# Turning the rows of 128-row expert tiles on TensorE, and other queues and engines for loads and casts

### What is the reference?

```python
h = x_rotated @ W_in + b_in                   # 4096 tokens x 256
probs = softmax(t @ W_gate + b_gate)          # 8 experts, top 2, shares normalized
mid = relu(einsum('nd,edh->neh', t, W1) + b1)   # D = 256, F = 1024
eout = einsum('neh,ehd->ned', mid, W2) + b2
moe_out = einsum('ne,ned->nd', route, eout)
out = x + (moe_out @ W_out + b_out)
```

### What does the change do?

In the units, TensorE turns the gathered rows (`turn_unit`, four transpositions a unit, within the first layer of the step before) and ScalarE copies them out of PSUM (`copy_rows`); the bounce and VectorE's transposition are left to the big tiles. VectorE makes the high part of the units' middle values. GpSimd's gathers for the units wait for the turning instead of the bounce. SyncE issues the later weight loads, in place of ScalarE.

```diff
--- before.py
+++ after.py
@@ -295,7 +295,6 @@
         s_mp = sem("mid_product")
         s_mf = sem("mid_relu")
         s_mh, s_mq = sem("mid_high"), sem("mid_split")
-        s_uh = sem("unit_mid_high")
         s_yp, s_ys = sem("y_product"), sem("y_ready")
         s_sc = [sem(f"rows_scattered{i}") for i in range(2)]
 
@@ -363,6 +362,10 @@
 
             return 16 * (H * ((a + 1) // 2 - 1) + halves(a))
 
+        def turned(v):
+
+            return 1 if v == 1 else v - NBIG + 2
+
         def cols(v):
 
             return TS if v < NBIG else P
@@ -429,15 +432,14 @@
                 sp.wait_ge(s_g[a % 2], rows_done(a))
                 if a >= 4:
                     sp.wait_ge(s_br[a % 2], 64 * (a // 2 - 1))
-                n = halves(a)
-                rows = rowbuf[a % 2 * TS:a % 2 * TS + n * P, :]
-                sp.dma_start(rows.rearrange("(h p) d -> p h d", h=n), gx[:, a % 2, 0:n]).then_inc(s_bw[a % 2], 16)
+                rows = rowbuf[a % 2 * TS:(a % 2 + 1) * TS, :]
+                sp.dma_start(rows.rearrange("(h p) d -> p h d", h=H), gx[:, a % 2]).then_inc(s_bw[a % 2], 16)
                 sp.wait_ge(s_bw[a % 2], 16 * (a // 2))
                 if a >= 4:
-                    sp.wait_ge(s_xv, last_step(a - 2) - 1)
+                    sp.wait_ge(s_xv, a - 3)
                 for q in range(4):
-                    sp.dma_start(gq[32 * q:32 * (q + 1), a % 2, 0:4 * n],
-                                 rows.rearrange("(j i) (q c) -> q i j c", j=4 * n, q=4)[q]).then_inc(s_br[a % 2], 16)
+                    sp.dma_start(gq[32 * q:32 * (q + 1), a % 2],
+                                 rows.rearrange("(j i) (q c) -> q i j c", j=4 * H, q=4)[q]).then_inc(s_br[a % 2], 16)
 
             def load_residual(q):
 
@@ -466,8 +468,13 @@
             load_w1(1)
             load_w2(1)
             for a in range(NTILE):
-                if a + 2 < NTILE:
+                if a + 2 < NBIG:
                     bounce(a + 2)
+                j = rank_of(a) + 2
+                if a < NBIG and phase(a) == 1 and j < E:
+                    load_w1(j)
+                if a < NBIG and phase(a) == 2 and j < E:
+                    load_w2(j)
                 if NBIG + 1 <= a < NBIG + NS // 2 - 1:
                     load_residual(a - NBIG - 1)
             for q in range(NS // 2 - 2, NS // 2):
@@ -588,8 +595,8 @@
                     if a == 0:
                         pool.wait_ge(s_r0p, 1)
                     else:
-                        if a == 1:
-                            pool.wait_ge(s_xp, 1)
+                        if a == 1 or a >= NBIG:
+                            pool.wait_ge(s_xp, turned(last_step(a)))
                         else:
                             pool.wait_ge(s_bw[a % 2], 16 * (a // 2))
                     gather(a + 2)
@@ -649,18 +656,6 @@
                 act.wait_ge(s_s, j + 1)
                 raw, high, _, scale = quarter(j, i)
                 s.activation(high, raw, ACT.Copy, scale=scale).then_inc(s_wh, 1)
-
-            def load_w1(j):
-                e = act.value_load(order_i[0:1, j:j + 1], min_val=0, max_val=E - 1)
-                act.wait_ge(s_wl, 4 * j - 2)
-                act.dma_start(raw1[:], W1[bass.ds(e, 1)].rearrange("e (p k) f -> p (e k) f", p=P)).then_inc(s_w1, 16)
-
-            def load_w2(j):
-                e = act.value_load(order_i[0:1, j:j + 1], min_val=0, max_val=E - 1)
-                act.wait_ge(s_wl, 4 * j)
-                act.dma_start(raw2[:], W2[bass.ds(e, 1)].rearrange("e (k p) f -> p (e k) f", p=P)).then_inc(s_w2, 16)
-                act.dma_start(b2b[:, j, :], b2[bass.ds(e, 1), :].rearrange("e d -> (e d)").partition_broadcast(P)
-                              ).then_inc(s_w2, 16)
 
             def copy_logits(g):
                 act.wait_ge(s_lgp, g + 1)
@@ -696,16 +691,15 @@
             s.activation(xsr[:, 0, 0:KD].rearrange("p m t -> p (m t)"), XB[0][:].bitcast(f16)[:, 0:KD * TS], ACT.Copy
                          ).then_inc(s_r0h, 1)
 
-            def copy_rows():
-
-                act.wait_ge(s_xp, 1)
-                s.activation(xsr[:, 1].rearrange("p m t -> p (m t)"), XB[1][:].bitcast(f16)[:, 0:2 * KD * TS], ACT.Copy
-                             ).then_inc(s_xc, 1)
-
-            def cast_mid(v, b):
-
-                act.wait_ge(s_mf, v * 4 + b + 1)
-                s.activation(mid_at(v, 0, b), midf[:, b, 0:2 * P], ACT.Copy).then_inc(s_uh, 1)
+            def copy_rows(v):
+
+                act.wait_ge(s_xp, turned(v))
+                a, half = place(v)
+                n = cols(v)
+                rows = slice(0, TS) if half is None else slice(half * P, (half + 1) * P)
+                s.activation(xsr[:, a % 2, :, rows],
+                             XB[v % 2][:].bitcast(f16)[:, 0:2 * KD * n].rearrange("p (m t) -> p m t", m=2 * KD),
+                             ACT.Copy).then_inc(s_xc, 1)
 
             def step(v):
                 r = act.value_load(tile_e[0:1, v:v + 1], min_val=0, max_val=E - 1)
@@ -722,12 +716,8 @@
                                          bias=b1p[:, bass.ds(r, 1), f:f + 1].rearrange("p e c -> p (e c)"),
                                          scale=cbits[:, 0, 1, bass.ds(r, 1)].bitcast(f32))
                     m.then_inc(s_mf, 1)
-                    if b == 1 and v == 0:
-                        copy_rows()
-                    if v >= NBIG and b:
-                        cast_mid(v, b - 1)
-                if v >= NBIG:
-                    cast_mid(v, 3)
+                    if b == 1 and (v == 0 or NBIG <= v + 1 < NSTEP):
+                        copy_rows(v + 1)
                 if v < NBIG and j + 1 < E:
                     if phase(v) == 0:
                         w1_squares(j + 1)
@@ -735,10 +725,6 @@
                     if 0 < phase(v) < 3:
                         for i in range(2):
                             piece(j + 1, 2 * (phase(v) - 1) + i)
-                    if phase(v) == 1 and j + 2 < E:
-                        load_w1(j + 2)
-                    if phase(v) == 2 and j + 2 < E:
-                        load_w2(j + 2)
 
             for v in range(NSTEP):
                 step(v)
@@ -1095,19 +1081,14 @@
                     ranks[a + 2] = rank_at(a + 2)
                 for b in range(4):
                     dve.wait_ge(s_mf, a * 4 + (b + 1))
-                    if a < NBIG:
-                        v.tensor_copy(mid_at(a, 0, b), midf[:, b, 0:n]).then_inc(s_mh, 1)
-                        dve.wait_ge(s_mh, a * 4 + (b + 1))
-                    else:
-                        dve.wait_ge(s_uh, (a - NBIG) * 4 + (b + 1))
+                    v.tensor_copy(mid_at(a, 0, b), midf[:, b, 0:n]).then_inc(s_mh, 1)
+                    dve.wait_ge(s_mh, a * 4 + (b + 1))
                     v.tensor_tensor(mid_at(a, 1, b), midf[:, b, 0:n], mid_at(a, 0, b),
                                     ALU.subtract).then_inc(s_mq, 1)
-                    if b == 1 and 2 <= a + 1 < NSTEP:
-                        t, half = place(a + 1)
-                        j8 = slice(0, 4 * H) if half is None else slice(4 * half, 4 * half + 4)
-                        dve.wait_ge(s_br[t % 2], 64 * (t // 2))
-                        v.transpose(xsv[:, t % 2, j8].rearrange("p j l k i -> p j (l k) i"),
-                                    gq[:, t % 2, j8].rearrange("p j (c m) -> p j m c", m=2 * KD)).then_inc(s_xv, 1)
+                    if b == 1 and 2 <= a + 1 < NBIG:
+                        dve.wait_ge(s_br[(a + 1) % 2], 64 * ((a + 1) // 2))
+                        v.transpose(xsv[:, (a + 1) % 2].rearrange("p j l k i -> p j (l k) i"),
+                                    gq[:, (a + 1) % 2].rearrange("p j (c m) -> p j m c", m=2 * KD)).then_inc(s_xv, 1)
                     if a < NBIG and b == 2 and phase(a) == 1 and j + 1 < E:
                         powers(j + 1, XB[a % 2][:, 0:2])
                 if a < NBIG and 0 < phase(a) < 3 and j + 1 < E:
@@ -1307,6 +1288,15 @@
                                   gxv[:, par, h, :, m], ident16[:])
                 last.then_inc(s_xp, 1)
 
+            def turn_unit(v):
+
+                a, h = place(v)
+                pe.wait_ge(s_g[a % 2], rows_done(a))
+                for m in range(2 * KD):
+                    last = tr(XB[v % 2][:].bitcast(f16)[:, m * P:(m + 1) * P],
+                              gxv[:, a % 2, h, :, m], ident16[:])
+                last.then_inc(s_xp, 1)
+
             def first_layer(a, par, e, count, rank=None, read=None):
                 if isinstance(a, int) and a == 0:
                     pe.wait_ge(s_r0h, 1)
@@ -1335,12 +1325,14 @@
                             pe.wait_ge(s_s, read)
                         if isinstance(a, int) and a == 0:
                             turn_tile(1, count)
+                        if isinstance(a, int) and a == NBIG - 1:
+                            turn_unit(NBIG)
 
             def first_unit(v):
 
                 u, par = v - NBIG, place(v)[0] % 2
```

(12 more changed lines are left out.)

### What does the profiler show before the change?

One profiled execution on the slowest core, in us unless ns is written; L12 is line 12 of the kernel. 1 busy time (PEld: TensorE's weight loads), 2 busy tenths in 40 slices (PEclk: granted clock), 3 DMA queues, 4 the chain that ended last, 5 costly groups with the idle time before them and its releaser, 6 DMA issues.

```text
span 528.6 us, 14275 instructions
## 1 busy us (share of the span) xinstructions
PE 490.0 (93%) x4510; PEld 425.3 (80%) x4511; DVE 375.7 (71%) x719; ACT 297.0 (56%) x608; POOL 226.3 (43%) x274
## 2 busy tenths in 40 slices
PE   7988983799999799999999999999999999993997
PEld 6555662688888688888888888889999999992886
DVE  4568986467867678876868769765668787864564
ACT  2342542576544764648555486344687878781663
POOL 4500007334637547275472764645555445221121
PEclk8798995899999899999999999999999999997899
DMA  6302734525535655356553553344456445134973
GB/s 231 141 1 88 245 138 143 174 61 171 177 110 164 188 167 179 114 170 189 169 172 113 178 183 91 92 115 113 126 149 175 138 147 147 52 112 141 409 292 133
DMA packets 75811, 80.61 MB, mean 152 GB/s; under 512 B 42983, under 2 KB 61740, under 8 KB 74732
## 3 DMA queue, kind: packets, MB, share of 16 engines
q1 hardware_dynamic: 58240, 43.67, 26.3%
q0 software_dynamic: 7936, 22.29, 12.9%
q10 hardware_dynamic: 9580, 13.94, 8.4%
HBM read 53.40 MB, written 26.48 MB: 151 GB/s over the span
## 4 chain that ended last, share of the span: by engine, by line
PE 53%; DMA 16%; issue 10%; DVE 8%; POOL 7%; SPq 1%; ACT 1%; ACTq 1%; DVEq 0%; POOLq 0%
PE bank L1365 10%; DMA gq<-rows_by_slot 7%; PE bank L1378 7%; PE bank L1216 6%; PE bank L1421 5%; DMA region<-z_by_token,src 5%; POOL region L569 4%; PE bank L1351 4%; PE bank L1353 4%; PE bank L1352 4%; POOL y_by_choice L577 3%; DMA rows_by_slot<-region 3%; PE bank L1327 2%; PE bank L1328 2%; PE bank L1329 2%
## 5 line engine op out<-in xcount | busy, mean ns | idle before, releaser
L721 ACT ACTIVATE region<-bank,b1p,cbits 128x256 f32<-128x256 f32 (+1 forms) x368 | 163.8, 521 | 125.7 <-PE bank L1329 53.1
L577 POOL DMA_INDIRECT y_by_choice<-region,dst x71 | 88.5, 1247 | 163.7 <-DVE region L1072 153.0
L1378 PE MATMUL bank<-w2s,region 128*128 x1200 | 135.1, 273 | 0.0
L1378 PEld LDWEIGHTS bank<-w2s,region 128*128 128x128 f16 x1200 | 117.1, 98 | 14.2 <-issue 0.7
L1103 DVE TENSOR_TENSOR region<-region 128x512 f16<-128x512 f32 (+1 forms) x184 | 103.7, 573 | 29.2 <-ACT region L708 24.8
L1327 PE MATMUL bank<-region,w1s 128*128 128x256 f16 x400 | 111.8, 279 | 8.0 <-DVE region L1109 5.7
L1328 PE MATMUL bank<-region,w1s 128*128 128x256 f16 x400 | 111.7, 279 | 0.0
L1329 PE MATMUL bank<-region,w1s 128*128 128x256 f16 x400 | 111.7, 279 | 0.0
L569 POOL DMA_INDIRECT region<-z_by_token,src x71 | 76.4, 1076 | 82.1 <-DVE src L1045 59.2
L1099 DVE CAST region<-region 128x512 f16<-128x512 f32 x100 | 44.8, 448 | 43.7 <-ACT region L721 43.2
L1109 DVE STREAM_TRANSPOSE region<-gq 128x1024 f16<-128x1024 f16 (+1 forms) x44 | 43.4, 986 | 23.5 <-DMA gq<-rows_by_slot 23.5
(11 more groups left out here) (253 smaller groups left out, 626.3 us busy)
## 6 DMA issues: line engine op xcount, KB each, us to landing
region<-in_L_ffn_W ACTq DMA_DIRECT2D x12, 1024.0 KB, 6.1
rows_by_slot<-region SPq DMA_DIRECT2D x33, 256.0 KB, 2.1
gq<-rows_by_slot SPq DMA_DIRECT2D x132, 64.0 KB
w1s<-y_by_choice SPq DMA_DIRECT2D x12, 512.0 KB, 9.7
w1s<-in_x SPq DMA_DIRECT2D x8, 512.0 KB, 8.6
z_by_token<-w1s SPq DMA_DIRECT2D x16, 256.0 KB, 2.3
region<-in_L_ffn_W SPq DMA_DIRECT2D x4, 1024.0 KB, 7.6
region<-in_x SPq DMA_DIRECT2D x8, 256.0 KB, 4.0
```

Source lines behind the costliest of these rows:

```text
L577: g.indirect_dma_start(out=ybuf, out_offset=bass.IndirectOffsetOnAxis(ap=at, axis=0), in_=ysb[:, a % 2, h, :], in_offset=None).then_inc(s_ ...
L721: m = s.activation(midf[:, b, c * n:(c + 1) * n], FB[b][:, c * n:(c + 1) * n], ACT.Relu, bias=b1p[:, bass.ds(r, 1), f:f + 1].rearrange("p ...
L1378: last = mm(YB[par][:, h * D:(h + 1) * D], mids[:, par, l, b, c * TS + h * P:c * TS + (h + 1) * P], w2_at(e, w, f), start=(f == 0 and l == ...
```

### How fast was the old version?

| | |
|---|---|
| three runs | 528.02, 530.51, 531.25 us |
| profiled execution | 530.51 us, its span 528.6 us |
| TensorE matmul busy | 490.0 us (93%) |
| VectorE busy | 375.7 us (71%) |
| ScalarE busy | 297.0 us (56%) |
| GpSimd busy | 226.3 us (43%) |

### Faster or slower?

New time over old: 1.0104, so slower.

The changed kernel took 536.16 us (median of 4 runs, 534.29 to 538.21), the kernel before 530.07 us on the same chip (4 runs, 528.02 to 531.25). The ratio is 1.0104, 95% interval 1.0058 to 1.015: 5.5 us slower, with 3 to 8 us in the interval (the two medians lie 6.1 us apart). The profiled execution took 537.41 us, its span is 535.3 us. Single runs of one kernel spread over some 10 us here, so the ratios carry the verdicts, and a profile is read for what waits for what. Some executions fall into a slower state, which the ratios leave out and the medians do not, and one profile is of such an execution (the changed kernel with W2's loads alone back on ScalarE).

What follows compares the result with a forecast made beforehand. The prediction took TensorE to bound the kernel in the units, where the change acts. From 530.5 us it added 5.5 us for transpositions and took off 1.5 us for the loads: 534.5 us, range 529.5 to 540.5.

Steps and rivals of the forecast that it cites:

- TensorE bounds the units, and what the change takes from other engines there is worth nothing: Units, 358 to 474 us: TensorE busy 115.99 of 116.00 us, so removing 21 transpositions and 84 ScalarE casts gains nothing.
- 84 transpositions at 65 ns, 5.5 us on the path: Units: 84 added 128x128 transpositions on TensorE, 60 to 70 ns each at full clock, add 5.5 us.
- Loads on SyncE's queue give a net 1.5 us back: 256-row stage: bounce reads go ahead of weight loads in one queue, returning 1.5 of 5.7 us of first-layer waits.
- The 6 us that the prediction gave for the load: 256-row stage: the 1 MB weight load at 204.32 us, right behind four bounce reads, needs about 6 us.
- The end keeps its chain: After the last unit: the kernel's end keeps its chain; no gain or loss was put on it.

### Why the time came out inside the range, though one step failed

The forecast was 534.5 us in 529.5 to 540.5; the kernel took 536.16 us, 5.5 us (1.04%) over the kernel before by the ratio. Within 1% had been given the largest chance, 0.52, and was narrowly missed, with 0.58 to 1.5% in the interval. The main cause of the slowdown is twofold, and each half was measured alone. First, 84 transpositions were added to TensorE, 80 of them in the stage where it is busy for 116.99 of 117.0 us: that stage grew to 121.1 us. Second, W2's load moved in SyncE's program behind the bounce (the write of a tile's rows to memory and the reads that bring them back in another order), was issued 4.0 us after its buffer was free, and made TensorE, which sums the squares of the next expert's weights, wait 5.9 us for ScalarE's squares of W2. With W2's load alone put back on ScalarE the kernel took 527.5 us, 0.68% less than the kernel before. A gain from W1's move hides most of the second half. That the forecast came so close is partly luck, as two errors cancel in part. The transpositions were put 1.4 to 1.9 us too high. The loads were put 3.4 us too low: they were to give 1.5 us back, and cost 1.9 us, which is the 5.5 us less the 3.6 us that the changed kernel loses with all loads back on ScalarE.

**TensorE bounds the units, and what the change takes from other engines there is worth nothing: right.** In the units (the 128-row steps) VectorE's 21 transpositions, the bounce and 84 ScalarE casts are gone. The stage still grew from 117.0 to 121.1 us, TensorE busy throughout in both. With each of the new transpositions made twice it grew by another 4.4 us, so if both sets cost the same, the relief of the other engines gave back some 0.3 us. With only the load queues changed in the kernel before, it took 117.1 us.

**84 transpositions at 65 ns, 5.5 us on the path: the mechanism right, the size too high.** The stage grew by 4.1 us for the 80 that lie in it, and by 4.4 us more when each was made twice: 51 to 55 ns each, the pace of the 128-column matmuls around them (55 ns). The 65 ns leaned on the eight transpositions at the start, 73 ns each, which ran at a lower clock and were followed by a matmul of another kind. With the loads back on ScalarE, the whole of the units' part cost a ratio of 1.0068, 3.6 us. The page "TensorE: Matmul & The Clock Gate" of the Trainium skill (section PE-mode transpose) gives some 275 ns for one of bf16 within a kernel; the trace lists 219 ns for each, but in the stream only the 51 to 55 ns count.

**Loads on SyncE's queue give a net 1.5 us back: wrong.** The prediction looked at one consumer, VectorE's transposition, and that outcome came: TensorE's waits for it fell from 5.7 to 1.7 us. What made them fall is not shown: with both loads moved TensorE now stops in the middle of a first layer, which also gives VectorE time, and with W1's load alone on SyncE the waits stayed (5.7 and 6.3 us in the two kernels). The 6 us that the prediction gave for the load stand on the profile's page (6.1 us) and not in the rows it named. The prediction did not ask who waits for the loads themselves. W2's load is used at the end of the next step, for squares that TensorE sums in the middle of the step after, and it came too late for that five times of six: it was issued 3.5 to 4.7 us after its buffer was free. Moving both loads in the kernel before gave 1.0021 (0.9979 to 1.0063), no gain. By the ratios two effects cancel in it: W1's load alone gave 0.9899, a gain of 5.4 us, so W2's costs about 1.2% there (1.0021 over 0.9899), and 1.7% in the changed kernel (1.0104 over 0.9932), some 6 to 9 us. Of these the profile shows 5.9 to 7.5 us as waits for the squares.

**What the prediction did not see at all: ScalarE stood at the W1 load.** In the kernel before, ScalarE waits 2.8 us at it in each of six experts, with the next tile's relus behind it. Issuing that load from SyncE gained 1.0% in the kernel before; issuing it from ScalarE half a step later gained 1.4% in the changed kernel (0.9932 where the old place gave 1.0068). In the run with the load half a step later VectorE's low fp16 parts of W2 followed those of W1 1.3 to 2.1 us sooner than in the kernel before. The single profiles don't show in which waits TensorE gets the time back; that stays open.

**The end keeps its chain: right,** 49.2 us and 49.8 us.

The page "DMA: Bandwidth & Descriptors" of the Trainium skill (section Issuing engines are not separate DMA queues) says that all queues share the same 16 engines, and that several issuing engines save the issue time alone, mostly a small thing beside the transfer. On the transfer the trace agrees: 5.8 us from SyncE, 6.1 us from ScalarE. What moved the time is the place in an engine's program: 4.0 us of waiting at one load, 2.8 us of held-up relus at the other, beside a 6 us transfer.

### What carries over to other kernels?

A DMA issued from an engine's program had two prices here besides its transfer: what stood ahead of it made it late (4.0 us), and what it waited for held up all that stood behind it (2.8 us). Before a load is moved between engines, read both from the timeline, when its buffer comes free and what that engine is doing then, and treat each load by itself: here one gained 1% and the other lost over 1% in one edit. And work added to the engine that was full all through a stage cost its pace in the stream times its count (51 to 55 ns, 80 times), however much it relieved the other engines.

### What did the hardware show?

A short stop of TensorE can cost more than itself. In the changed kernel a wait of 1.82 us for the squares ended at 212.7 us, and the granted clock, 1.00 before it, stood at 0.50 (1.2 in place of 2.4 GHz) from 214 to 216 us:

```profile
214.00:216.00 2.00, 2.00 (x12) 1.39 (x11) 1.87 (x3) 1.35 (x3) 1.70 (x2) 0.50 0.70 172
216.00:218.00 2.00, 2.00 (x14) 1.56 (x13) 0.26 (x1) 0.50 (x2) 0.15 (x1) 0.69 0.65 156
218.00:220.00 2.00, 2.00 (x21) 1.79 (x20) 1.97 (x4) 0.59 (x2) 0.00 (x0) 1.00 0.32 114
```

In 2 us it started 12 matmuls, where it starts 21 at full clock. By the three rows the loss is 1.0 + 0.6 us on top of the wait. The kernel before has the same fall in its profile, after a wait of 3.07 us for VectorE's transposition that ended at 178.5 us (0.50 from 180 to 182 us), and so does the kernel before with both loads on SyncE, after 2.23 us. Not every stop was followed by a fall: after waits of 1.68 and 1.74 us in the changed kernel, and of 1.66 us with all loads back, the clock stayed at 1.00. In the profile of the run with all loads back, whose longest wait for the transposition was 1.7 us, no 13 us slice between 93 and 474 us is below 0.9, and that was the fastest of its 12 runs. So whether a late load or a late bounce stops TensorE in a run may make part of the spread between runs; that was not tested.

Transpositions of 128x128 fp16 run at the pace of the matmuls around them, with a granted clock of 1.00 through the whole unit stage, with 80 or 160 of them in it. In the last big tile four of them moved the next matmul from 0.11 to 0.33 us after the one before, 55 ns each.
